# Statistics of the norms taken by DVE tile by tile where the residual is written, and ACT's table for the root loaded there too

**Profile.** The page is one execution under the profiler, slowest core; times in us unless marked ns, Lnnn a source line. Parts: engine busy times, 40 slices in busy tenths (PEclk is TensorE's granted clock), DMA queues, the critical chain, the costliest instruction groups (busy, mean ns, idle before and its releaser), DMA issues. The chain is left out here.

```text
span 2740.4 us, 35685 instructions
## 1 busy us (share of the span) xinstructions
PE 2093.0 (76%) x12825; PEld 1475.7 (54%) x12872; DVE 1566.4 (57%) x3069; ACT 1096.9 (40%) x2222; POOL 1017.2 (37%) x1048
## 2 busy tenths in 40 slices
PE   6666759999838888847244988878999968697755
PEld 2333347667627777824113544446888845554444
DVE  6877655544445555545887555544545555355466
ACT  3255535455414444411472354532344424212534
POOL 2766517456635565632350133321223212100011
PEclk8666779999969999978666898988999989798777
DMA  3222110000024444410101000020000000010000
GB/s 136 70 59 60 40 50 19 11 12 16 5 98 144 159 147 149 138 50 0 46 0 38 2 3 3 4 101 0 1 1 1 1 1 3 13 35 1 2 37 16
DMA packets 48431, 114.59 MB, mean 42 GB/s; under 512 B 5472, under 2 KB 18144, under 8 KB 46976
## 3 DMA queue, kind: packets, MB, share of 16 engines
q1 hardware_dynamic: 46720, 108.10, 12.0%
q0 software_dynamic: 1536, 4.20, 0.5%
HBM read 100.09 MB, written 11.14 MB: 41 GB/s over the span
## 5 line engine op out<-in xcount | busy, mean ns | idle before, releaser
L1755 POOL TENSOR_SCALAR l0f_probs<-l0f_probs,l0f_tot 128x128 f32<-128x128 f32 (+1 forms) x256 | 201.6, 806 | 143.4 <-DVE l0f_tot L1706 142.8
L1977 PE MATMUL ps<-l0f_xh,l0f_wh 128*128 128x256 f32 x480 | 148.1, 308 | 49.5 <-DVE l1x_dBu L620 28.0
L1226 DVE TENSOR_REDUCE l2a_a_max<-ps 128x6 f32<-128x768 f32 x128 | 119.4, 954 | 87.6 <-PE ps L1078 87.0
L2927 POOL TENSOR_TENSOR l2x_probs<-l2x_probs,l2x_rc 128x512 f32<-128x512 f32 x64 | 66.5, 1039 | 268.1 <-DVE l2x_rc L2842 268.1
L1282 POOL TENSOR_SCALAR_AFFINE_SELECT l2a_a_probs<-l2a_a_probs 128x256 f32<-128x256 f32 (+1 forms) x192 | 88.3, 484 | 170.5 <-ACT l2a_a_probs L1188 148.6
L2092 POOL TENSOR_TENSOR l0f_wl<-l0f_raw,l0f_wh 128x1024 fp32r<-128x1024 f32 x60 | 141.7, 2373 | 17.4 <-ACT l0f_wh L2017 17.4
L1978 PE MATMUL ps<-l0f_xl,l0f_wh 128*128 128x256 f32 x480 | 139.8, 291 | 0.0
L1979 PE MATMUL ps<-l0f_xh,l0f_wl 128*128 128x256 f32 x480 | 139.8, 291 | 0.0
L1631 ACT ACTIVATE l0f_probs<-ps,l0f_neg 128x128 f32<-128x128 f32 (+1 forms) x256 | 104.3, 424 | 87.1 <-DVE l0f_neg L1696 87.1
L645 POOL TENSOR_TENSOR l1x_y<-l1x_y,l1x_hc 128x512 f32<-128x512 f32 x64 | 80.7, 1281 | 126.8 <-DVE l1x_hc L636 126.8
L1977 PEld LDWEIGHTS ps<-l0f_xh,l0f_wh 128*128 128x128 f32 x480 | 95.4, 199 | 57.4 <-issue 31.5
(11 more groups left out here) (757 smaller groups left out, 5886.6 us busy)
## 6 DMA issues: line engine op xcount, KB each, us to landing
l0f_raw<-in_e_l0f SPq DMA_DIRECT2D x60, 512.0 KB, 3.6
l0x_bc<-scratch_bc SPq DMA_DIRECT2D x32, 512.0 KB, 4.7
l0f_raw_d<-in_e_l0f SPq DMA_DIRECT2D x60, 256.0 KB, 3.7
scratch_rows<-zero SPq DMA_DIRECT2D x1, 3840.0 KB, 18.9
l0f_xb<-scratch_rows SPq DMA_DIRECT2D x15, 256.0 KB, 4.1
scratch_results<-l0f_yb SPq DMA_DIRECT2D x15, 256.0 KB, 4.3
l0f_slab<-in_g_l0f SPq DMA_DIRECT2D x8, 448.0 KB, 3.3
l1f_raw<-in_w_l1f SPq DMA_DIRECT2D x1, 3072.0 KB, 9.9
```

What stands on the lines that cost most here:

```text
L1226: dve.tensor_reduce(M[:, 2 * half:2 * half + 2, j, :], src.rearrange("p a (c n) -> p a c n", c=NB_), AX.X, ALU.max).then_inc(*unit_max.tick())
L1755: last = pool.tensor_scalar(pr[:, u % 3, a, r], pr[:, u % 3, a, r], tot[:, u % 3, qt, a:a + 1], None, ALU.mult)
L1977: pe.matmul(out, hi, xh[:, j % 2, c, :], start=c == 0, stop=False)
```

**Starting point.**

| what | value |
|---|---|
| median of three runs | 2745.11 us (2743.95 to 2745.9) |
| the profiled execution, its span | 2741.67 us, 2740.4 us |
| busy PE, DVE, ACT, POOL | 76%, 57%, 40%, 37% of the span |
| eight statistics, eight aggregations of one norm | 2.71 us, 0.64 us |
| table loads ahead of the root of a norm | 13, of 1283 ns each |
| DVE's idle time ahead of the reciprocal, third norm of `l2f` and norm of `l1a` | 0.28 us, 1.62 us |
| landing of `l1f_raw` after its issue, 3072 KB | 9.9 us |
| landing of `l3f_raw` after its issue, 2438 KB | 9.1 us |

**Computes.**

```python
def _layernorm(x, axis=-1): ...   # (x - mean) / sqrt(var + 1e-5) over the features
x = x + _L0_attn_ref(_layernorm(x, axis=-1), ...)
x = x + _L0_xattn_ref(ctx_1024, _layernorm(x, axis=-1), ...)
x = x + _L0_ffn_ref(_layernorm(x, axis=-1), ...)
...
x = x + _L3_ffn_ref(_layernorm(x, axis=-1), ...)
return x
```

**Change tried.** Where a stage writes the last of the residual, DVE also takes the statistics of the tiles already written, one tile behind the adds (two at a time where two tiles are added together), and the eight aggregations behind the last; the next norm reads these. ACT is given a root of a constant column in the stage before, with nothing to wait for, so that the table is loaded there. One add of the whole residual becomes eight.

```diff
+    def statistics(self, src, tiles, written):
+        self.dve.wait_ge(*written)
+        for t in tiles:
+            self.dve.bn_stats(self.st[:, t, :], src[:, t, :]).then_inc(*self.sig("v").tick())
+    def aggregate(self):
+        self.dve.wait_ge(*self.sig("v").now())
+        for t in range(NT):
+            self.dve.bn_aggr(self.mv[:, t, :], self.st[:, t, :])
+    def root_table(self):
+        self.act.activation(self.idle[:, :], self.ones[:, 0:1], ACT.Sqrt)
...
@@ Norm
-    def dve(self, rms, nth=1, half=False):
+    def dve(self, rms, nth=1, half=False, collected=False):
...
+        mv = k.mv if collected else self.mv
...
+        if not collected:
+            for i in range(NT):
+                dve.bn_stats(st[:, i, :], src[:, i, :]).then_inc(*v.tick())
+            dve.wait_ge(*v.now())
+            for i in range(NT):
+                dve.bn_aggr(mv[:, i, :], st[:, i, :]).then_inc(*v.tick())
+            dve.wait_ge(*v.now())
@@ out_projection
         turn.act()
+        k.root_table()
...
                 k.dve.tensor_tensor(acc[:, t, :], acc[:, t, :], k.ps[:, (4 + t) % 8, 0:D], ALU.add).then_inc(*v.tick())
+                now = v.now()
+                if t:
+                    k.statistics(acc, [t - 1], written)
+                written = now
+            k.statistics(acc, [NT - 1], written)
+            k.aggregate()
@@ finish
+            k.root_table()
...
-                dve.tensor_tensor(xv, xv, ps[:, b, :], ALU.add)
+                dve.tensor_tensor(xv, xv, ps[:, b, :], ALU.add).then_inc(*v.tick())
+                now = v.now()
+                if b:
+                    k.statistics(k.x, [2 * b - 2, 2 * b - 1], written)
+                written = now
+            k.statistics(k.x, [NT - 2, NT - 1], written)
+            k.aggregate()
@@ l2_cross, add(b)
                 dve.tensor_tensor(xv, xv, ps[:, 5, :], ALU.add).then_inc(*added.tick())
+                k.statistics(k.x, [2 * b, 2 * b + 1], added(b + 1))
+                if b == NB - 1:
+                    k.aggregate()
@@ l2_ffn, the experts, at_dve
-            dve.wait_ge(*added(8 * NE))
-            dve.tensor_tensor(k.x[:, :, :], k.x[:, :, :], h[:, :, :], ALU.add)
+            for t in range(NT):
+                dve.wait_ge(*added(8 * (NE - 1) + t + 1))
+                dve.tensor_tensor(k.x[:, t, :], k.x[:, t, :], h[:, t, :], ALU.add).then_inc(*v.tick())
+                now = v.now()
+                if t:
+                    k.statistics(k.x, [t - 1], written)
+                written = now
+            k.statistics(k.x, [NT - 1], written)
+            k.aggregate()
```

More of the change, by code:

```diff
@@ L191, in __init__ @@
         self.ones = self.kf[:, 160:288]
+        self.st, self.mv, self.idle = sb("norm_st", [P, NT, 6]), sb("norm_mv", [P, NT, 2]), sb("idle", [P, 1])
         self.rank = self.kf[:, 288:352].rearrange("p (t e) -> p t e", t=NT)
@@ L274, in __init__ @@
         self.st, self.mv, self.r = sb("st", [P, NT, 6]), sb("mv", [P, NT, 2]), sb("r", [P, NT])
-    def dve(self, rms, nth=1, half=False):
+    def dve(self, rms, nth=1, half=False, collected=False):
         k, dve, v = self.k, self.k.dve, self.k.sig("v")
-        st, mv, r, dst, src = self.st, self.mv, self.r, self.dst, self.src
+        st, r, dst, src = self.st, self.r, self.dst, self.src
+        mv = k.mv if collected else self.mv
         ms, sq, xn = k.sig("mean_square"), k.sig("root"), k.sig("normed")
[L280 to L285, removed]
+        if not collected:
[5 more added lines that the diff above has]
+            dve.wait_ge(*v.now())
         if rms:
@@ L661, in at_act @@
                 act.activation(g[:, 2 * b:2 * b + 2, :], z[:, 2 * b:2 * b + 2, :], ACT.Tanh).then_inc(*tanh.tick())
+            k.root_table()
         def at_dve():
-            norm.dve(False, half=True)
+            norm.dve(False, half=True, collected=True)
             for b in range(NB):
@@ L1450, in at_dve @@
             def at_dve():
-                ln.dve(False, 1)
+                ln.dve(False, 1, collected=True)
                 k.dve.wait_ge(*normed(8))
@@ L1719, in add @@
                 dve.tensor_tensor(hv, hv, ring("O", g, i), ALU.add).then_inc(*added.tick())
+                if g == NG - 1:
+                    k.statistics(h, [2 * i, 2 * i + 1], added(4 * g + i + 1))
+                    if i == 3:
+                        k.aggregate()
             for hf in range(2):
@@ L1897, in at_dve @@
         def at_dve():
-            norm.dve(True)
+            norm.dve(True, collected=True)
             turn.dve()
@@ L2148, in l0f_experts @@
             dve.wait_ge(*added(t + 2))
-            dve.scalar_tensor_tensor(k.x[:, t, :], yg[:, 1, t, :], slots.weight[1][:, t:t + 1], h[:, t, :], ALU.mult, ALU.add)
+            dve.scalar_tensor_tensor(k.x[:, t, :], yg[:, 1, t, :], slots.weight[1][:, t:t + 1], h[:, t, :], ALU.mult, ALU.add).then_inc(*k.sig("v").tick())
+            now = k.sig("v").now()
+            if t:
[3 more added lines that the diff above has]
+        k.aggregate()
+        k.root_table()
         k.barrier()
@@ L2190, in at_dve @@
             def at_dve():
-                norm.dve(False)
+                norm.dve(False, collected=True)
                 turn.dve()
@@ L2284, in at_dve @@
                     dve.wait_ge(*pj(t + 1))
-                    dve.tensor_tensor(k.x[:, t, :], k.x[:, t, :], ps[:, (2 + t) % 8, 0:D], ALU.add)
+                    dve.tensor_tensor(k.x[:, t, :], k.x[:, t, :], ps[:, (2 + t) % 8, 0:D], ALU.add).then_inc(*v.tick())
+                    now = v.now()
+                    if t:
+                        k.statistics(k.x, [t - 1], written)
+                    written = now
+                k.statistics(k.x, [NT - 1], written)
+                k.aggregate()
             def at_pool():
@@ L2503, in add @@
                 dve.tensor_tensor(k.x[:, t, :], k.x[:, t, :], ob[:, t % 2, :], ALU.add).then_inc(*added.tick())
+                if t:
+                    k.statistics(k.x, [t - 1], added(t))
             for n in range(N + 1):
@@ L2512, in at_dve @@
                 add(t)
+            k.statistics(k.x, [NT - 1], added(NT))
+            k.aggregate()
         def at_pool():
@@ L3274, in at_dve @@
                 dve.wait_ge(*o_ps(t + 1))
-                dve.tensor_tensor(k.x[:, t, :], k.x[:, t, :], ps[:, t, 0:S], ALU.add)
+                dve.tensor_tensor(k.x[:, t, :], k.x[:, t, :], ps[:, t, 0:S], ALU.add).then_inc(*v.tick())
+                now = v.now()
+                if t:
+                    k.statistics(k.x, [t - 1], written)
+                written = now
+            k.statistics(k.x, [NT - 1], written)
+            k.aggregate()
         at_pe()
```

**Outcome.** About level: a run takes 0.28% less time than it did.

The changed kernel takes 2736.32 us, the median of 16 executions (2725.72 to 2748.2), against 2744.5 us for 16 executions of the kernel before in the same series (2739.11 to 2750.51). The ratio is 0.9972, 95% interval 0.9961 to 0.9983: about 7.7 us saved, between 4.7 and 10.7. The execution in the trace took 2727.8 us, one of the shortest of the sixteen; its span is 2726.6 us.

A forecast was written before the change was run, and what follows sets the result against it. DVE was taken to set the time at every stage boundary. Terms 16.5 + 4 + 0.2 - 2.2 - 0.5 + 1.2 gave 19 us, called 18 after other waits: 2727 us, range 2720 to 2736; faster 0.9, same 0.07, slower 0.03.

The forecast's parts named there:

- Statistics fit between adds that come 0.86 us apart: Nine norms: one 0.34 us statistic fits each 0.44 us idle gap, netting about 2.0 us per norm; 16.5 us after waits.
- Table loads behind the wait: In three norms the table load lies on the path; moving it earlier saves 1.34 us each, 4 us in all.
- The second scan's finish: Nearly back-to-back adds: eight statistics lengthen it about 3.2 us, the next stage's weights are asked for later; minus 2.2 us.
- Other waits inside the stages: 1.5 us off the nine norms for waits on PE or weights; 0.7 off the last norm's 1.9 for chained DVE work.
- One add made eight: The one large residual add of 2.29 us, split into eight, costs about 0.5 us.
- the forecast's terms for them: Boundary gains: nine norms at 2.0 us, table loads 4, first scan norm 0.2, split add minus 0.5, last norm 1.9.
- A longer rest: Clock rival for the doubled statistics: a higher granted clock repays half the added boundary time; about 2762 us against 2779.

**Why the prediction was wrong.**

The forecast was a saving of 18 us, to 2727 us, in a range of 2720 to 2736. The kernel took 2736.3 us and saved 7.7 (4.7 to 10.7). **The main cause: the 13 stage boundaries, each from a stage's first residual add to the reciprocal of the next norm, did give 20.7 us (131.8 us before, 111.1 after, and within 0.6 us the same in three executions), but about 12 us of it came back in the rest, the insides of the stages: 3 to 8 us as waits, mainly for weights, and what is left, about 4 to 9 us in an execution of median length, because TensorE ran the same matmuls longer at a lower granted clock.** In traces of three executions of 2727.8, 2728.8 and 2741.2 us the insides took 2600.8, 2601.7 and 2613.5 us, against 2593.9 and 2596.4 in two of the kernel before. Compared matmul by matmul, those whose clock level changed account for +0.9, -2.8 and +13.8 us of that, and all else for +6.1, +8.1 and +3.4. The 12 us are worked out from medians (2744.5 - 20.7 = 2723.8, and 2736.3 was measured), and the clock's 4 to 9 us are what the waits leave of them: an estimate, as no execution of median length is in a trace.

- **Statistics fit between adds that come 0.86 us apart, and such a norm nets 2.0 us.** Right: 2.1 us in five of the nine norms of this kind (`l0x`, `l1x`, the third of `l2f`, `l3x`, `l3f`); 1.7 in the third of `l0f` and 2.4 in `l2x`. `l1a` gave 3.4 with its table load; `l2a` met a fill, below.
- **Table loads behind the wait cost 1.3 us in three norms.** Right: DVE's wait for the root fell from 1.62 to 0.34 us in the first norm of `l0f` and in `l1a`, and from 1.61 to 0.34 in the first of `l2f`. The loads had to move with the statistics: with the statistics moved and the loads left where they were, the boundaries took 122.2 us instead of 111.1, because other loads had been hidden by the very statistics that left. The Trainium skill, "ScalarE: Activation LUTs", section "What ACT_TABLE_LOAD costs", puts a switch at 1283 ns plus a drain of about 1380. The trace agrees on the first (1283 ns in every load); no such second part shows, as the wait fell by 1.28 us.
- **The second scan's finish delays the weights of `l1f`, 2.2 us lost.** Right in kind, a little small: the boundary gained 0.4 us and the stage lost 3.2, net 2.8. With only this norm, the fills and one add put back, the stage returned to 117.0 us from 120.1.
- **Other waits inside the stages, 1.5 us for TensorE or weights and 0.7 us in a loop of `l2x`.** They came, at about that size or above: TensorE waits 1.29 us for weights in `l2a` and 2.56 us in `l3f`, and by an estimate the statistics in the loop of `l2x` cost 1.1 to 1.3 us (the change of its inside less that of TensorE's busy time in it). With the 2.2 us for `l1f` the sum had 4.4 us of waits; 3.4 to 8.1 came.
- **One add made eight costs 0.5 us.** Measured 0.36, of which 0.12 is a fill.
- **Not foreseen: GpSimd's fills.** At the heads of `l2a`, `l2f` and `l3a` a small DVE operation of 0.17 us took 1.79, 3.50 and 0.30 us, until the fill beside it ended: 5.1 us. With the fills moved behind the norm's scalings the operation took 0.17 us; in `l2a` the wait for weights then grew from 1.29 to 2.81 us, so the total gained nothing there. The Trainium skill, "SBUF — State Buffer", section "Who interferes with whom", says that DVE in a two-port mode, which `tensor_scalar` can enter, and a GpSimd instruction exclude each other for the whole instruction, and that DVE work outside these modes with one SBUF input does not contend. The trace agrees: the statistics ran beside the same fill at 2.71 us, as without it. Without the fills the boundaries would have given 25.8 us, where the forecast's terms for them come to 23.6 (18 + 4 + 0.2 - 0.5 + 1.9).
- **The step that failed: the sum took TensorE's time inside every stage as fixed, a term put at nothing without a reason, and put the fills at nothing too.** With the fills, and less the wait of 3.2 us in `l1f`, the boundaries gave 17.5 us; that this is near the 18 forecast is luck, as the fills took 5.1 us and the other waits are not yet in it. Of the clock: in the experts of `l0f` PE was busy 325.9 us before the change and 329.4 and 332.2 us after it, for 2098 matmuls; in the attention of `l2a` 297.3 before, 300.8 and 309.5 after, for 2499, at a granted clock of 0.85, 0.85 and 0.82. Other stages went the other way (the attention of `l3a` from 127.1 to 123.3 us), so the sum over the stages went from -2.8 to +13.8 us. The levels are 1.2 and 2.4 GHz, and the projection in `l0f`'s router, at the lower one for its whole length after the change, took 7.00 instead of 4.58 us.
- **Why the clock came out worse is not settled.** A longer rest is not paid back: with the statistics of the kernel before taken twice, 32.5 us more in its boundaries cost 32.4 us (28.5 to 36.5), while its experts, too, took 442.1 instead of 437.0 us. Shifting the stages either way moved it. Two traces of the kernel before agree to 0.1 us in twelve of thirteen stages, but its 16 executions spread over 11 us. Those of the changed kernel spread over 22 us, the longer ones at a lower mean granted clock (2725.7 us at 0.853, 2748.2 at 0.842; the correlation over the 16 is -0.77). No run held the clock fixed.

**What to carry to other kernels.**

Sum the boundary and the inside of each stage apart, in more than one execution, before a saving of half a per cent is judged: here the first gave 20.7 us, and the second, where next to nothing was edited, took about 12 of them back. When work leaves the head of a stage, look at what ran beside it: a fill, a table load or a weight load that it had hidden may be the next wait. Where a stage asks for its weights at its start and they land last, a shorter head gains nothing unless the request moves too: in `l2a`, with the fill moved, 1.4 us less at the boundary became 1.5 us more of waiting for weights.

**What the runs showed of the hardware.**

A fill by GpSimd held up a DVE TENSOR_SCALAR of 128x8 for its whole length (3.50 us instead of 0.17) and did not touch BATCH_NORM_STATS2 (2.71 us with and without it). The granted clock of TensorE made the same program take 2728.8 us in one execution and 2741.2 us in another, at mean clocks of 0.852 and 0.841: of 11.9 us more inside the stages, the matmuls whose level changed account for 15.3, and waits were 3.5 us shorter. The largest single difference is in one stage: 369.0 and 376.4 us over the attention of `l2a`, PE busy 300.8 and 309.5 us.
